# Silu as tanh and a VectorE product, inverse square roots as a GpSimd power

### Which function is being tuned?

```python
x = jax.nn.silu(x_prev * conv_w[:, 0] + x * conv_w[:, 1])   # x_prev: one step earlier
q = jax.nn.silu(x @ Wq)
k, v, g = x @ Wk, x @ Wv, x @ Wg
...                                    # q, k rotated; heads of 8 and 16
logits = jnp.einsum('bhld,hdr->bhlr', v, router_w)           # 2 routes
scores = jax.nn.softmax(logits, axis=-1)
...                                    # products of q and k, causal sums of v
o = (o - mu) / jnp.sqrt(var + EPS)
out = (jax.nn.silu(g) * o.reshape(b, l, d)) @ Wout
```

### What was edited?

Silu(z) is z (1 + tanh(z/2)) / 2: ScalarE computes the tanh, VectorE the product (1 + tanh) z. The halves that are left out are taken up by constants in the coefficients and in the variance. For the convolution, VectorE's product and ScalarE's copy of the high part move into a new step, m_silu, behind the second half's convolution. The additions of EPS stay on VectorE; x to the power -0.5 is computed by GpSimd, in the place of a Sqrt on ScalarE and a reciprocal on VectorE. The list MIX_ORDER is the same.

```diff
@@ plan, both mixers
     for name, c in MIX_ORDER[1]:
         do("m_" + name, 1, c)
+        if name == "conv1":
+            do("m_silu", 1, c)
@@ ScalarE
-                if step == "rstd":
-                    a, z = k
-                    r = rstd_of[at]
-                    q.wait_ge(*eps_added.after(r))
-                    e.activation(std[:, a:z], std[:, a:z], ACT.Sqrt).then_inc(rooted.next(r), 1)
...
                 elif step in ("m_conv0", "m_conv1"):
                     w, c = k
                     f, conv = int(step[-1]), M["conv"]
+                    q.wait_ge(*convolved.after(w, c, f))
+                    e.activation(M["th"][:, f, :], conv[:, f, :], ACT.Tanh, scale=0.5).then_inc(
+                        conv_tanh.next(w, c, f), 1)
+                elif step == "m_silu":
+                    w, c = k
                     if c >= 3:
                         q.wait_ge(*kv_made.after("v", w, c - 3, 3))
-                    q.wait_ge(*convolved.after(w, c, f))
-                    e.activation(conv[:, f, :], conv[:, f, :], ACT.Silu).then_inc(silued.next(w, c, f), 1)
-                    q.wait_ge(*silued.after(w, c, f))
-                    copy(M["C_hi"][:, c % 3, f, :], conv[:, f, :]).then_inc(c_high.next(w, c, f), 1)
+                    for f in range(KT):
+                        q.wait_ge(*silued.after(w, c, f))
+                        copy(M["C_hi"][:, c % 3, f, :], M["conv"][:, f, :]).then_inc(c_high.next(w, c, f), 1)
@@
-                        e.activation(M["qg"][:, r, l, :], bank[kb][:, 0:MIX_LOGIT], ACT.Silu)
+                        e.activation(M["qg"][:, r, l, :], bank[kb][:, 0:MIX_LOGIT], ACT.Tanh, scale=0.25)
                         copy(M["lg"][:, r, l, :],
-                             bank[kb][:, MIX_LOGIT:MIX_K]).then_inc(gated.next(w, c, l), 1)
+                             bank[kb][:, MIX_LOGIT:MIX_K]).then_inc(gate_tanh.next(w, c, l), 1)
@@
-                elif step == "m_variance":
-                    w, c = k
-                    q.wait_ge(*var_made.after(w, c))
-                    e.activation(M["small"][9][:, :, :], M["small"][8][:, :, :], ACT.Sqrt).then_inc(
-                        dev_made.next(w, c), 1)
@@ VectorE
-                    e.tensor_scalar(std[:, a:z], moments[:, a:z, 1], EPS, None, ALU.add).then_inc(
+                    e.tensor_scalar(var_eps[:, a:z], moments[:, a:z, 1], EPS, None, ALU.add).then_inc(
                         eps_added.next(r), 1)
-                    q.wait_ge(*rooted.after(r))
-                    e.reciprocal(rstd[:, a:z], std[:, a:z]).then_inc(inverted.next(r), 1)
                     q.wait_ge(*inverted.after(r))
@@
+                elif step == "m_silu":
+                    w, c = k
+                    for f in range(KT):
+                        conv = M["conv"][:, f, :]
+                        q.wait_ge(*conv_tanh.after(w, c, f))
+                        e.scalar_tensor_tensor(out=conv, in0=M["th"][:, f, :], scalar=1.0, in1=conv, op0=ALU.add,
+                                               op1=ALU.mult).then_inc(silued.next(w, c, f), 1)
+                elif step == "m_gates":
+                    w, c = k
+                    for l in range(BATCH):
+                        kb, qg = bank_of[(step, w, c, l)][0], M["qg"][:, c % 2, l, :]
+                        q.wait_ge(*gate_tanh.after(w, c, l))
+                        e.scalar_tensor_tensor(out=qg, in0=qg, scalar=1.0, in1=bank[kb][:, 0:MIX_LOGIT],
+                                               op0=ALU.add, op1=ALU.mult).then_inc(gated.next(w, c, l), 1)
@@
-                elif step == "m_scale":
-                    w, c = k
-                    q.wait_ge(*dev_made.after(w, c))
-                    e.reciprocal(inv_dev, dev).then_inc(dev_inverted.next(w, c), 1)
@@ GpSimd
+            e.memset(power[:, :], -0.5).then_inc(power_set.next(), 1)
             e.memset(mask[:, 0:SEQ - P], 0.0)
             e.wait_ge(dma_bias, 32)
             e.wait_ge(dma_w[0], 16)
             e.tensor_scalar(bias[:, 0, :], bias[:, 0, :], SCALE_A, None, ALU.mult)
             e.tensor_scalar(raw[:, 0:512], raw[:, 0:512], SCALE_A, None, ALU.mult).then_inc(scaled.next(), 1)
-            for step, *k in STEPS:
-                if step == "a_bias":
+            for at, (step, *k) in enumerate(STEPS):
+                if step == "rstd":
+                    a, z = k
+                    r = rstd_of[at]
+                    q.wait_ge(*power_set.after())
+                    q.wait_ge(*eps_added.after(r))
+                    e.tensor_tensor(rstd[:, a:z], var_eps[:, a:z], power[:, 0:z - a], ALU.pow).then_inc(
+                        inverted.next(r), 1)
+                elif step == "a_bias":
@@
+                elif step == "m_variance":
+                    w, c = k
+                    q.wait_ge(*var_made.after(w, c))
+                    e.tensor_tensor(M["small"][9][:, :, :], M["small"][8][:, :, :],
+                                    power[:, :].rearrange("p (l h) -> p l h", h=MIX_H), ALU.pow).then_inc(
+                                        dev_inverted.next(w, c), 1)
```

### Where does the old version spend its time?

How to read it: one execution, slowest core, us unless ns; L and a number is a source line. 1 busy time by engine, 2 the same in 40 slices (tenths; PEclk the granted TensorE clock), 3 DMA queues, 4 the chain that set the end, 5 groups by cost and what they waited for, 6 DMA issues and landing times.

```text
span 1411.5 us, 23470 instructions
## 1 busy us (share of the span) xinstructions
PE 1257.3 (89%) x8128; PEld 1090.0 (77%) x8128; DVE 1025.5 (73%) x2881; ACT 851.0 (60%) x2224; POOL 684.4 (48%) x713
## 2 busy tenths in 40 slices
PE   3899999999999999999966946999989989997784
PEld 2789999999999999999856835677677767775784
DVE  5776666666666666667737976788878868885596
ACT  2656665666666566666554524778768767775661
POOL 1734435253442624423438653556556556774453
PEclk9999999999999999999988978999999999999896
DMA  4000000000000000100021120000000000000001
GB/s 136 1 31 1 31 1 31 1 1 31 1 31 1 1 31 1 31 1 1 1 68 38 38 89 1 1 1 1 1 2 1 1 1 1 1 1 1 1 15 46
DMA packets 16198, 23.88 MB, mean 17 GB/s; under 512 B 5840, under 2 KB 13392, under 8 KB 15056
## 3 DMA queue, kind: packets, MB, share of 16 engines
q1 hardware_dynamic: 16080, 22.37, 5.1%
HBM read 20.27 MB, written 2.10 MB: 16 GB/s over the span
## 4 chain that ended last, share of the span: by engine, by line
PE 61%; DVE 21%; ACT 11%; POOL 3%; issue 3%; DMA 1%; POOLq 0%; SPq 0%; DVEq 0%; ACTq 0%
PE bank L827 16%; PE bank L829 16%; PE bank L828 16%; PE bank L838 6%; PE bank L1065 4%; ACT b_probs L1132 3%; DVE bank L1405 2%; DVE m_oo L1568 2%; DVE b_qr L1660 2%; DVE stats L1331 1%; DVE b_Ul L1343 1%; ACT b_Qh L1088 1%; DVE b_Ql L1343 1%; ACT b_PT L1088 1%; DVE OP_lo L1343 1%
## 5 line engine op out<-in xcount | busy, mean ns | idle before, releaser
L1741 POOL TENSOR_TENSOR a_probs<-a_probs,a_rinv 128x128 f32<-128x128 f32 (+3 forms) x256 | 184.2, 720 | 393.1 <-DVE a_rinv L1412 393.1
L1405 DVE CUSTOM_DVE_ANT_0 bank<-bank,mask 128x128 f32<-128x128 f32 (+3 forms) x512 | 249.3, 488 | 9.7 <-PE bank L829 7.9
L1132 ACT ACTIVATE a_probs<-bank,a_negmax 128x128 f32<-128x128 f32 (+3 forms) x256 | 135.2, 528 | 171.0 <-DVE a_negmax L1405 171.0
L1741 POOL TENSOR_TENSOR b_probs<-b_probs,b_rinv 128x256 f32<-128x256 f32 (+2 forms) x192 | 166.2, 872 | 132.8 <-DVE b_rinv L1412 126.3
L1132 ACT ACTIVATE b_probs<-bank,b_negmax 128x128 f32<-128x128 f32 (+3 forms) x256 | 134.7, 526 | 69.1 <-DVE b_negmax L1405 68.4
L838 PE MATMUL bank<-ident_f,b_probs 128*128 128x128 f32 x640 | 118.3, 283 | 19.9 <-ACT b_PT L1088 18.5
L1343 DVE TENSOR_TENSOR a_PTl<-bank,a_PTh 128x128 fp32r<-128x128 f32 (+3 forms) x256 | 124.3, 486 | 8.9 <-ACT a_PTh L1088 0.3
L1088 ACT ACTIVATE a_PTh<-bank 128x128 fp32r<-128x128 f32 (+3 forms) x256 | 110.2, 431 | 31.4 <-PE bank L838 31.2
L1088 ACT ACTIVATE b_PT<-bank 128x128 f32<-128x128 f32 (+3 forms) x256 | 110.6, 433 | 12.0 <-PE bank L838 11.9
L838 PE MATMUL bank<-ident_f,a_probs 128*128 128x128 f32 x640 | 112.8, 275 | 5.6 <-DVE a_PTl L1343 5.6
L827 PE MATMUL bank<-OP_hi,a_W_hi 128*128 128x512 f32 x256 | 105.4, 412 | 13.7 <-DVE a_W_lo L1343 12.6
(11 more groups left out here) (187 smaller groups left out, 4187.5 us busy)
## 6 DMA issues: line engine op xcount, KB each, us to landing
raw<-wa SPq DMA_DIRECT2D x8, 1024.0 KB, 4.8
X<-x SPq DMA_DIRECT2D x4, 512.0 KB, 8.4
b_wo<-wout_b SPq DMA_DIRECT2D x4, 512.0 KB, 4.2
out<-X SPq DMA_DIRECT2D x16, 128.0 KB, 1.8
b_qbt<-wqb_t SPq DMA_DIRECT2D x8, 128.0 KB, 2.5
b_wqraw<-wqb_pe SPq DMA_DIRECT2D x8, 128.0 KB, 4.1
raw<-wmix SPq DMA_DIRECT2D x2, 384.0 KB, 4.3
b_tabs<-rope_tab SPq DMA_DIRECT2D x1, 768.0 KB, 4.3
```

Source lines behind the costliest of these rows:

```text
L1132: e.activation(probs[:, n % 2, i, 0:cols], bank[kb][:, 0:cols], ACT.Exp, bias=negmax[:, n % 8, i:i + 1], scale=-1.0, accum_out=rowsum[:, n ...
L1405: e.tensor_tensor_reduce(s_ap, s_ap, mask[:, SEQ - cols:SEQ], -1.0, 3.0e38, ALU.add, ALU.min, (a_negmax, b_negmax)[w][:, n % 8, i:i + 1]). ...
L1741: e.tensor_tensor(pr, pr, (a_rinv, b_rinv)[w][:, n % 8, i:i + 1].to_broadcast([P, cols]), ALU.mult).then_inc(normed[w].next(n, i), 1)
```

### How long did it take before?

| | |
|---|---|
| median of 3 runs | 1414.08 us |
| the profiled execution | 1413.31 us, span 1411.5 us |
| busy: TensorE / VectorE / ScalarE / GpSimd | 1257.3 / 1025.5 / 851.0 / 684.4 us |
| ScalarE table loads | 18, of 1283 ns each |

### Faster or slower?

Change in run time: +7.3%.

The changed kernel takes 1517.01 us (1514.95 to 1519.66, 4 runs) against 1413.91 us (1412.25 to 1414.71, 4 runs): the ratio is 1.0732, with a 95% interval of 1.0719 to 1.0745, so 103 us slower. The profiled execution has a span of 1517.9 us, against 1411.5 us.

A forecast was written before the change was run, and what follows sets the result against it. The prediction took the start and the two mixers to decide the time, with attention a bound by TensorE. Start +6, products +14 and table loads -9 summed to +11 us, so 1425 us, range 1416 to 1434 us.

The forecast's parts named there:

- The step that failed: At the inverse roots moved to GpSimd: the power, which has no row, taken as under 1 us for 64 columns.
- the start: At the kernel's start: GpSimd waits for bias and first weights before its first root, VectorE loses about 10 us: +6 us.
- the products: In both mixers: VectorE's gate and convolution products add 12.5 us of work per mixer, 8 and 6 us counted: +14 us.
- the loads: At mixer entries, inside mixers and before the attentions' first exponentials: 18 table loads of 1.28 us go, 9 us counted back.
- The way to not being slower: In both mixers: products fill VectorE's waits, cost 2 us, loads give back 9 us: 1413 us; chances 0.07 faster, 0.1 unchanged.

### Why was the prediction wrong?

**The main cause is the power on GpSimd.** Eight inverse roots of 128x64 variances moved from a Sqrt of 0.26 us on ScalarE and a reciprocal of 0.55 us on VectorE to a power of 10.58 us on GpSimd. It stands between a chunk's variance and the scaling of y, which GpSimd does too, with GpSimd's work for the next chunks behind it; in the second mixer all four powers are on the chain of work that ended last, 42.2 of 157.7 us. With a multiplication of the same tiles in its place (0.35 us) the changed kernel fell from 1517.01 to 1454.74 us, and the power put into the kernel before, alone, made it 61.1 us slower. That is 61 to 62 of the 103 us.

**The step that failed** is the one that took the power "as under 1 us for 64 columns". It rested on no row; it was wrong by a factor of over 10. The trace after gives the scale: 1.04 us for 4 columns, 2.27 for 12 and 10.58 for 64, which is 9.54 us for 60 more columns, or about 0.16 us a column. The forecast named the missing row, yet gave it no term in the sum and no place in the range, 1416 to 1434 us. Term by term, the forecast had 6 us for the start, 14 us for the products, 9 us given back by the loads and nothing for the power; the runs showed 7.5, 32.4, about 0 and 61 to 62 us.

**Its neighbours did not price it.** The multiplication of the same tiles took 0.35 us, and the power 30 times as long. The Trainium skill, "GPSIMD Engine Reference", section "Elementwise — side-by-side cycle accounting", describes a loop on GpSimd that spends cycles for each element, and gives 4497 ns for an addition of 2048 columns. An estimate by this figure of the Trainium skill for 64 columns is 0.14 us plus the cost of one instruction: the multiplication is of that order and the power is not, so the figure for an addition can't stand for another operation.

**The start went by the mechanism that was forecast.** The prediction said that VectorE would lose about 10 us because GpSimd first waits for the bias and the weights, and that the start would cost 6 us. VectorE stood for 11.0 us, the first projection came 7.1 us later, and with the scaling of bias and weights put behind the first power 7.5 us came back. The low part of the weights ended at 30.3 us and not near 29.2 us, as the forecast had it: VectorE stood another 2.39 us for the second power, of 12 columns, while the low part itself took 2.28 us and not 3.59 us.

**The products were mis-sized, and by the wrong mechanism.** The forecast added 12.5 us of VectorE work to each mixer and counted 14 us in both as path. The Silu part alone, with all roots as before, cost 32.4 us (1448.67 us); the mixers grew by 31.9 us. Little of that is the work: with all products cut to one column the kernel kept 30 of the 32 us, and with the gate products alone cut 27 us; the mixers were 4.8 and 4.4 us shorter. The convolution's part alone, with the gates by Silu on ScalarE, cost 10.8 us (1424.41 us); the gates cost the other 22 to 24 us.

Before, a PSUM bank of gates was free as soon as ScalarE had read it, 0.6 us after it began (1315.54 to 1316.11 us). Now it goes from TensorE to ScalarE to VectorE before it is free: with the Silu part alone this took 1.2 us in the second mixer's first chunk (1332.85 to 1334.02 us) and 4.7 us in its third, where VectorE came late (1375.78 to 1380.48 us). VectorE, in order, either stands at the product until the tanh of the next chunk is there, with the sums of the chunk before (products of queries and keys) held up behind it (35.8 instead of 27.9 us after the second mixer's start, and 29.9 us with the convolution's part alone); or, with the products later in its order, the sums come at 28.6 us and TensorE waits 14.3 us for the banks instead, and only 5.3 us are won, 1.3 us of them in the mixers. So it is shown that the gates' part costs 22 to 24 us, that the length of the products is a small share of it, and that both places cost nearly the same. That the hand-over itself is the price is argued: no run takes it away and leaves the rest.

**The table loads gave back almost nothing, net.** The forecast counted 9 us, and 17 of 18 loads went. The changed kernel with a multiplication for the mixer's power and GpSimd's scaling behind its first power has a single load left and took 1447.26 us; Silu alone, with 17 loads, took 1448.67 us (1444.63 to 1450.67), and the two mixers took 265.2 and 265.5 us. The powers of the layer norms are part of that balance. From the EPS addition to the first normalising on VectorE it is 3.3 us at the second mixer's entry (1360.24 to 1363.54) and was 2.2 us before (1300.31 to 1302.50), load included. At the entry of attention b it is 3.3 us (895.92 to 899.23) and was 0.8 us (841.12 to 841.94), which is half of the 5.1 us by which attention b grew; the other half stays open, as this stretch differs by up to 2.8 us even between kernels that have it alike (459.2 us before, 461.9 us with Silu alone). What the loads cost by themselves was not tried.

Every load here took 1283 ns. The Trainium skill, "ScalarE: Activation LUTs", section "What ACT_TABLE_LOAD costs", gives about that, and a drain of about 1380 ns besides for a switch to another set. The trace before shows no such drain at the second mixer's entry: the operation ahead of a load ended at 1306.64 us, the load began at 1306.65 us and the next operation at 1307.94 us. After the change ScalarE computes exp and tanh with a single load. The Trainium skill, "ScalarE: Activation LUTs", section "Table sets: the hidden batching unit", has exp and tanh in one set, and the trace agrees.

**The way to not being slower**, by products that fill VectorE's waits at 2 us of path while the loads give back 9 us, missed too. VectorE did stand idle, but at the new hand-over: 28.7 us ahead of the gate products.

### What carries over to other kernels?

Before work moves to another engine, find a row of that operation on that engine, or let the range carry its absence: an operation's neighbours there (0.35 us for a multiplication) need not tell its price (10.58 us for a power). A function moved between engines also moves a place in an in-order queue: ask what stands ahead of it there, and what it will then hold up. Splitting the read of a PSUM bank between two engines kept the bank longer here (0.6 us before, 1.2 to 4.7 us after), and shorter arithmetic gave little of the time back (4.4 of 31.9 us in the mixers).

### What was not expected of the hardware?

- GpSimd's power costs about 0.16 us a column of 128 rows: 1.04 us for 4, 2.27 us for 12, 10.58 us for 64. A multiplication of 64 columns took 0.35 us.
- A switch of ScalarE's function table took 1.30 us in all at the second mixer's entry, from the end of one operation to the start of the next, hardly more than the load itself.
- VectorE's product of two tiles in SBUF took 0.84 us in the mean for 512 columns, 0.69 us in the median; in the first mixer two of them took 3.49 us from 773.72 us on, while GpSimd's products ran from 773.71 to 777.69 us. Whether the one slowed the other was not tried.
